# Fourth layer's attention: three of four chunks of values weighed by VectorE in one operation, one by ScalarE

**Trace summary.** One profiled execution on the slowest core, in us unless ns is written; L12 is line 12 of the kernel. 1 busy time (PEld: TensorE's weight loads), 2 busy tenths in 40 slices (PEclk: granted clock), 3 DMA queues, 4 the chain that ended last, 5 costly groups with the idle time before them and its releaser, 6 DMA issues.

```text
span 4755.8 us, 74946 instructions
## 1 busy us (share of the span) xinstructions
PE 3720.9 (78%) x19152; PEld 2473.0 (52%) x19152; DVE 3206.7 (67%) x8314; ACT 2668.5 (56%) x8902; POOL 2714.8 (57%) x3273
## 2 busy tenths in 40 slices
PE   6888999836499999869567777679999956666665
PEld 2346666535244444559345555555556545555554
DVE  9975777463499999875778888743333446666753
ACT  6855877523288888735347777732333336566522
POOL 5777777777788888327067777530000047777244
PEclk9989999858599999979779989899999977777788
DMA  3023333525233333332456666510000023333334
GB/s 135 22 56 93 93 91 91 87 64 143 77 91 91 91 92 91 45 100 91 142 161 179 179 178 179 137 50 1 14 14 7 12 86 104 105 103 103 47 124 146
DMA packets 278825, 441.41 MB, mean 93 GB/s; under 512 B 114083, under 2 KB 192781, under 8 KB 278157
## 3 DMA queue, kind: packets, MB, share of 16 engines
q0 software_dynamic: 124624, 331.70, 27.3%
q1 hardware_dynamic: 147230, 98.37, 7.3%
q10 hardware_dynamic: 6560, 6.55, 0.4%
HBM read 368.84 MB, written 67.60 MB: 92 GB/s over the span
## 4 chain that ended last, share of the span: by engine, by line
PE 41%; POOL 18%; DVE 17%; issue 14%; DMA 4%; ACT 4%; DVEq 2%; SPq 0%; POOLq 0%; ACTq 0%
PE PB L2032 7%; PE PB L3192 7%; POOL bigt L1028 7%; POOL bigt L2684 5%; PE PB L3176 4%; PE PB L1584 2%; PE PB L2042 2%; PE PB L732 2%; PE PB L2566 2%; PE PB L1572 2%; DVE XNT L2967 2%; DVE bigt L711 1%; PE PB L2054 1%; PE PB L2049 1%; POOL iotai L346 1%
## 5 line engine op out<-in xcount | busy, mean ns | idle before, releaser
L2566 PE MATMUL PB<-XNT 128*128 128x260 f32 x1760 | 583.0, 469 | 24.0 <-DVE bigt L2538 21.5
L2004 POOL DMA_INDIRECT bigt<-YTAB,bigt x440 | 492.2, 1119 | 119.9 <-issue 118.0
L2684 POOL DMA_INDIRECT bigt<-ZTAB,DO x440 | 446.5, 1015 | 135.8 <-issue 121.5
L1028 POOL DMA_INDIRECT bigt<-HTAB,bigt x440 | 424.9, 966 | 149.4 <-issue 87.4
L365 POOL DMA_INDIRECT RECS<-bigt x391 | 387.5, 991 | 167.1 <-issue 80.2
L723 ACT ACTIVATE bigt<-bigt 128x128 f16<-128x128 f16 x1214 | 373.9, 388 | 142.9 <-DVE bigt L696 142.9
L2650 ACT ACTIVATE XNT<-bigt 128x65 f32<-128x65 f32 x1768 | 446.3, 336 | 0.0
L2566 PEld LDWEIGHTS PB<-XNT 128*128 128x128 f32 x1760 | 361.9, 227 | 82.7 <-DVE XNT L2446 25.8
L2032 PE MATMUL PB<-bigt 128*128 128x512 f32 x880 | 398.8, 595 | 3.0 <-DVE bigt L2224 3.0
L732 PE MATMUL PB<-bigt 128*128 128x440 f16 x1564 | 351.3, 354 | 27.9 <-ACT bigt L723 20.3
L2102 ACT ACTIVATE bigt<-bigt 128x64 f32<-128x64 f32 x1320 | 327.5, 334 | 80.1 <-DVE bigt L2205 80.1
(11 more groups left out here) (491 smaller groups left out, 9567.4 us busy)
## 6 DMA issues: line engine op xcount, KB each, us to landing
bigt<-YTAB,bigt POOLq DMA_INDIRECT x552
bigt<-SRT SPq DMA_DIRECT2D x56, 128.0 KB, 2.4
OUTS<-bigt SPq DMA_DIRECT2D x56, 128.0 KB, 2.3
SRT<-bigt SPq DMA_DIRECT2D x11, 640.0 KB, 9.7
bigt<-HTAB,bigt POOLq DMA_INDIRECT x440, 2.8
bigt<-ZTAB,DO POOLq DMA_INDIRECT x440, 2.8
KVTAB<-bigt SPq DMA_DIRECT2D x25, 258.0 KB, 2.3
YTAB<-bigt SPq DMA_DIRECT2D x10, 640.0 KB, 10.3
```

The lines of the kernel that those rows point to most:

```text
L1028: e.indirect_dma_start(out=Gt[:, g % GB, j, :], out_offset=None, in_=HTAB, in_offset=bass.IndirectOffsetOnAxis(ap=SO[:, g * G + j:g * G + ...
L2004: e.indirect_dma_start(out=Gt[:, g % GB, j, :], out_offset=None, in_=YTAB, in_offset=bass.IndirectOffsetOnAxis(ap=SO[:, g * G + j:g * G + ...
L2566: m = e.matmul(self.PV[n % len(self.PV)], self.OH[:, g % self.MB, j, :], self.msg[:, g % self.MB, j, :], start=(k == 0), stop=(k == self.H ...
L2684: e.indirect_dma_start(out=dst[:, j, :], out_offset=None, in_=table, in_offset=bass.IndirectOffsetOnAxis(ap=DO[:, g * G + j:g * G + j + 1] ...
```

**Old kernel.**

- median of three runs: 4759.25 us (4756.81 to 4762.56)
- the profiled execution's own time: 4757.51 us
- its span: 4755.8 us
- busy share of the span: PE, DVE, ACT, POOL: 78%, 67%, 56%, 57%
- first and last gather of the fourth layer's attention start at: 3856.4 us and 4435.2 us of the span

**Task.**

```python
    z = jnp.einsum('nd,hdf->nhf', h, W)                     # 4 heads of 64
    es = jnp.einsum('nhf,hf->nh', z, a_src)
    ed = jnp.einsum('nhf,hf->nh', z, a_dst)
    e = jax.nn.leaky_relu(es[src] + ed[dst], SLOPE)
    e = jnp.where(e == 0.0, NEG, e)
    m = jax.ops.segment_max(e, dst, num_segments=N)
    ...
    ex = jnp.exp(e - m[dst])
    denom = jax.ops.segment_sum(ex, dst, num_segments=N)
    ...
    alpha = ex / safe
    out = jax.ops.segment_sum(alpha[:, :, None] * z[src], dst, num_segments=N)
```

**Modification.** In the fourth layer's attention `own` goes from 2 to 3: VectorE's operation takes 780 columns in place of 520, and ScalarE does four activations per group, for the last chunk alone, in place of eight. ScalarE signals `weighed3` once per group, as before. Two expressions are clamped so that they hold for `own` of 3; for the third layer's attention (`own` of 1) they give what they gave.

```diff
-                self.weighed3 = marks("weighed3", NG, 3 - own)
+                self.weighed3 = marks("weighed3", NG, max(1, 3 - own))
...
             def act_weighed(self, n):
 
                 m = self.weighed3
-                return m.sem, m.base + (2 - self.own) * (n // 2) + n // 2 + (n % 2 + 1 if self.own == 1 else 1)
+                return m.sem, m.base + max(0, 2 - self.own) * (n // 2) + n // 2 + (n % 2 + 1 if self.own == 1 else 1)
...
             att = Attention(ACC, 18, 12, Lags(oh=1, turn=3, oht=6, side=8, tl=18, scan=20, back=21, split=23, node=24, top=27,
-                                              edge=28, shift=30, msg=31, total=33, add=35), (3, 7, 6), 2, 3)
+                                              edge=28, shift=30, msg=31, total=33, add=35), (3, 7, 6), 3, 3)
```

**Effect.** The edit hardly moved the run time (+0.37%).

The kernel after takes 4778.3 us (median of nine runs, 4773.6 to 4788.55), the kernel before on the same chip 4760.47 us (ten runs). The ratio is 1.0037 with a 95% interval of 1.0027 to 1.0047: slower by about 18 us. The profiled execution of after took 4781.97 us, with a span of 4780.2 us.

The account below looks back on a forecast made before the run. GpSimd's gathers were taken to bound the kernel and keep their pace; only the tail moves, VectorE's added work against ScalarE's relief, about -1 us in sum. Forecast 4758.5 us, no measurable change, range 4751 to 4767 us.

Parts of the forecast that it names:

- The attention was bound by GpSimd: From 3900 to 4400 us GpSimd's 380 gathers and their gaps fill the whole 500 us; the pace of the gathers stays.
- The wide operation: VectorE's weighing operation at 780 columns: estimated 0.95 us, 0.26 us more per group and 1.0 us per set.
- waiting for rows once per set: VectorE's 5.8 us wait per set for gathered rows absorbs the added work, leaving a wait of 4.8 us.
- The relief of ScalarE: ScalarE loses four of eight activations per group, 4 us per set, none of it on the path of the gathers.
- fewer and longer fp32 operations of VectorE should not stretch the gathers: In the attention, VectorE's longer operations leave gathers at their usual time, since one lying under such an operation took 0.94 us.
- the term for stretched gathers: Lengthening of GpSimd's gathers by VectorE's wider operations: none expected in the main forecast.
- The rival that I named: Wider operations stretch one in four of 440 gathers by 0.1 us or more, VectorE paces the tail: about 4772 us; slower 0.06.
- The tail: Last 35 us or so, behind the last gather, limit shared by VectorE and ScalarE: the only part that moves, about -1 us.
- the 2 to 3 us that this was to give back: Second stretch of the tail, where ScalarE is busier: its some 12 us less work may give back 2 to 3 us.

**Why the prediction was wrong.**

The prediction was no measurable change, 4758.5 us with a range up to 4767; measured were 4778.3 us, slower by 0.37% (0.27 to 0.47%).

**Main cause.** VectorE's weighing operation reads both of its tensors from SBUF, and a gather that GpSimd starts while such an operation runs doesn't end before 0.82 us behind the operation's end. The attention is paced by GpSimd's gathers, 0.946 us each where nothing holds them and with 0.30 us between them, so each held gather lengthens it. With 780 columns in place of 520 the operation held up 47 gathers for 24.1 us in sum where it had held up 9 for 5.3; the time from the first gather to the last grew from 578.8 to 599.2 us. With the same 780 columns, but the weights read from PSUM, the operation was as long (0.96 us), none of the 51 gathers that started under it was long, and the kernel took 4742.0 us against 4765.78 of before on that chip. (It also had one more activation per set and two PSUM banks for the sums in place of three.)

**What held.** The attention was bound by GpSimd, as forecast, and stayed so: the idle time between the 440 gathers was 133.7 us before and 133.8 after. The wide operation took 0.963 us (forecast 0.95), ScalarE's activations halved, and VectorE went on waiting for rows once per set, 5.9 us where 4.8 was forecast, in good part because the held gathers made a set some 0.8 us longer (366 gathers in 500 us in place of 380). VectorE's added work as such held up no gather: with a one-input reduction of 416 ns behind each weighing the kernel before stood at a ratio of 0.9992. The relief of ScalarE was neither the loss nor a gain that could be seen: with ScalarE still doing the dropped activations into spare columns the kernel took 4783.64 us, a ratio of 1.0051 (1.0034 to 1.0068) beside the 1.0037 (1.0027 to 1.0047) of the change.

**The step that failed** was "fewer and longer fp32 operations of VectorE should not stretch the gathers". It rested on one pair of rows: a gather of 0.94 us beside a weighing operation of 0.73 us. The gather had started at 4202.04 us and the operation at 4202.05. It was the gather that came first, and such a gather is not held. The right pair is one in which the gather starts inside the operation: at 4219.95 us in the kernel after, 0.46 us behind the start of a 0.96 us operation, for 1.33 us. So the term for stretched gathers, put at nothing, was some 20 us. The kernel before had the evidence in plain sight: a median gather of 946 ns beside a mean of 1015 and a longest of 1960. That is 30 us above the median over 440 gathers, and I did not ask what made them.

**The rival that I named** was of the right kind: that the wider operations collide with the gathers. I priced it at "one in four of the 440 by 0.1 us or more", 4772 us for all, and gave slower 0.06. The size per gather was wrong: the wide operation held one gather in nine, for 0.51 us each (24.1 / 47). A collision is not a slight drag on many gathers but the rest of an operation for a few.

**The tail** was forecast at -1 us and came out at +1.4 us. ScalarE's work in it fell from 29.6 us of 35 to 19.1, but the 2 to 3 us that this was to give back did not come: with ScalarE still doing the dropped activations the tail was as long (44.4 us, against 44.3). VectorE was busy for 28.8 of the 35 us and TensorE for 27.5; which of them kept the tail long was not tested. This term is small beside the other.

**Why this time it was expensive.** VectorE starts each set when the set's last gathered rows land, so its operations stand in nearly the same places against the gathers, which come every 1.25 us, in every set. A shift of less than a tenth of a microsecond decides whether a gather is held (0.03 us behind the operation's start it was not, 0.04 us behind it was), and one held gather moves all that follow. In the kernel before, the making of the one-hot matrices (L2423, 26 gathers for 20.9 us) and the scaling of an accumulator row (L2530, 18 for 4.0) held up gathers, and the weighing mostly did not. Cut into 520 and 260 columns, the same products cost VectorE 0.15 us more per group, and yet the kernel was at 0.9994 of before (0.9984 to 1.0003): a gather held by the first part got in before the second, and the one-hot operation held 9 gathers in place of 27. A one-input reduction added to the kernel after, which does nothing but shift the rest, brought it to 1.0004.

**What stays open** is how the 18.8 us divide between the greater length and the other places. With the 780 columns cut in two the weighing held 46 gathers for 0.34 us each, in the kernel after 47 for 0.51 us each, which puts some 8 us on the longer hold; the rest went with the places, and the runs don't separate it further. That the gather reads SBUF only at its start is inferred from which gathers were held, not shown. That the changed kernel fared so much worse than the kernels close to it is in good part luck of the places.

The Trainium skill, "SBUF — State Buffer", section "Who interferes with whom", has the rule, that two SBUF inputs of VectorE contend with a reading GpSimd instruction, over an exclusive lock, and that issue order decides who blocks. The runs agree for the gather that comes second: it ended 0.82 us behind the operation. Where the gather came first the lock doesn't show: a 520-column operation that began together with a gather took 0.73 us in place of 0.69, and did not wait for the gather's 0.94 us.

**What to carry to other kernels.**

Where GpSimd's gathers set the pace, count for each VectorE operation whether both of its inputs lie in SBUF, and compare the mean of a gather with its median before trusting that VectorE is off the path. To cost a longer operation, look for gathers that start inside it, not for ones that merely overlap it. Look whether one of the two inputs can lie in PSUM: here reading the weights from there gave 0.9958 of before, with VectorE doing three quarters of the weighing. Cutting the operation won back the loss as well (0.9994 of before), but here most of that came from where the operations then stood, and need not come elsewhere.

**What I had not expected of the hardware.**

- The edge is sharp. Gathers that began up to 0.03 us behind the start of the weighing went through in 0.94 or 0.95 us, those that began 0.04 to 0.09 us behind it waited for its end (1.43 to 1.72 us, 24 gathers in the traces of six kernels).
- A waiting gather gets in between two two-input operations that follow each other at once: 1.34 us for the gather at 4217.38 us in the split version, the first operation's rest and 0.82 us.
- Adding work to VectorE did not make the kernel slower but slightly faster: 0.41 us more per group gave a ratio of 0.9983 (0.9974 to 0.9993). The gathers took 5.6 us less in sum, as the one-hot operation stood elsewhere against their starts; the trace shows 1.8 of the 8 us of the ratio, and the rest stays open.
- A 780-column product with one input in PSUM took as long as with both in SBUF (958 and 963 ns):

```profile
L2447 DVE TENSOR_TENSOR XNT<-bigt,PB 128x780 f32<-128x780 f32 x95 | 91.0, 958 | 0.0
```
